# Softmax sums of a cross-attention head spread by a matrix of ones, with the reciprocal taken on the spread sums

## The chip, the cores and the metric

The kernel runs on one core of one Trainium2 chip. The metric is device time in microseconds of one execution, median of several. TensorE (PE) multiplies matrices and writes PSUM; VectorE (DVE), ScalarE (ACT) and GpSimd (POOL) work on tiles of up to 128 partitions; SyncE (SP) issues the transfers. Each engine runs its own instructions in the order in which they were written, and semaphores order the engines among each other.

## The reference

One decoder layer for four sequences of 256 rows with 512 features: self-attention (32 heads of 16), cross-attention to a context of 1601 rows (32 query heads of 128 that share 8 key and value heads), a gated low-rank feed-forward part, and a layer norm after each. The change touches the cross-attention alone:

```
scores = jnp.einsum('blkgd,bmkd->bkglm', q, k) * scale
attn = jax.nn.softmax(scores, axis=-1)
o = jnp.einsum('bkglm,bmkd->blkgd', attn, v).reshape(B, L, NHEAD * HDIM)
return o @ Wo + bo
```

## The kernel before, in words

The four sequences run one after the other. In each the self-attention comes first, then the cross-attention (some 550 us of the 720 of a sequence), then the feed-forward part. Products in the cross-attention are made in three fp32r products of high and low parts: every fp32 operand is split into a part rounded to fp32r and the rest.

In the cross-attention the scores of a head lie with the keys on the partitions and the 256 queries along the free axis: 13 tiles of 128 keys, taken two at a time in 7 steps (NSL). A hand-written pipeline runs over slots g, seven to a head: every stage has an offset, and a stage at offset k handles step s of head h in slot 7h + s + k. The offsets stand in lines 75 and 76. All engines loop over the same slots, and inside a slot the order of the stages is fixed for each engine. For head h:

- SCORE (-13): TensorE makes the scores of a step in one of two PSUM banks; ScalarE copies them to SBUF (`kept_s`, L721, L719), VectorE keeps a running maximum over the steps (`mxa`, L931, and L928 for the last one).
- MAX_TURN, MAX_COL, MAX_ROW (-6, -5, -4): TensorE turns the 512 columns of maxima into the bank `mbank` (L1220), VectorE reduces them to a column (`mcol`, L938), TensorE spreads the column over the partitions (L1228), ScalarE copies it out (`mrow`, L729).
- SHIFT (-4): GpSimd subtracts the maximum (L534). EXP (-3): ScalarE takes the exp twice, rounded to fp32r (`ph`, L739) and in fp32 into PSUM (L744). LOW (-2): VectorE takes the difference (`pl`, L949) and adds up the exps of the steps (`sua`, L953, L957). VALUE (0): TensorE weighs the values into `dn`.
- SUM_FOLD (5): GpSimd folds the two halves of the sums (`suc`, L542). SUM_COL (6): TensorE sums over the partitions into two columns of `mbank` (L1237, products of one column in fp32, four passes in the trace), VectorE takes the reciprocals of 128x2 (`rs`, L964). SUM_ROW (7): TensorE spreads these over the partitions by two transposes (L1307) into the second half of `mbank`. HEAD_SUM (7): ScalarE copies `dn` to `orw` (L754), VectorE multiplies it by the spread reciprocals (L971). HEAD_END (9): GpSimd adds the bias and splits the result for the output product (L553, L555, L557).

Slot 7 of a head is slot 0 of the next one. In slot 7 VectorE's order is: low parts of the jobs of the slot before, `pl` and `sua` of the next head, the head's normalization, the last maximum (L928) of the head after the next. Two slots later it takes that head's L938. TensorE's order in a slot is: scores, spread maxima, spread reciprocals, jobs, column sums, weighing, turned maxima.

Between the stages TensorE runs jobs, all through two PSUM banks: the K, Q, V projections and the output product O. K and V jobs fall on some heads only (a group of K jobs every four heads, a stretch of V jobs every eight), a Q job on each. ScalarE takes the high part of a job's result and VectorE the low part (L904, L909, L913) or, for O, the sum (L898). During the first sequence GpSimd also splits the weights as they arrive (L524, L526), three pieces to a head for 22 heads.

Of the kernel before, what the change touches and what calls it, by code (L numbers as in the profile page):

```python
# [36 lines left out]
P = 128  # L37
B, S, D = 4, 256, 512
DC = D // P
TB = S // P  # L40
# [35 lines left out]
MAX_TURN, MAX_COL, MAX_ROW, SUM_FOLD, SUM_COL, SUM_ROW, HEAD_SUM, HEAD_END = -6, -5, -4, 5, 6, 7, 7, 9  # L76
# [108 lines left out]
def build(nc, x, x_t, ctx_t, ws, wso, wk_in, wv_in, wq_in, wo_in, bo_s, bo_x, wb, wga, wlb, rope, consts, wk2, wv2, wq2, wo2, out, nb=B):  # L185
    with ExitStack() as ctx:
# [8 lines left out]
        identb = sb("identb", [P, P], BF16)  # L195
        maskb = sb("maskb", [P, 2, P], BF16)
# [66 lines left out]
        orw = sb("orw", [P, 2, S])  # L263
# [7 lines left out]
        suc = sb("suc", [P, S])  # L271
        mcol = sb("mcol", [P, TB])
        rs = sb("rs", [P, TB])
# [29 lines left out]
        sz_ok, sf_ok = (sem(n) for n in ("sz_ok", "sf_ok"))  # L303
        pv_mm, rd_mm, oc_ok, nm_ok, oh_ok, ot_ok = (sem(n) for n in ("pv_mm", "rd_mm", "oc_ok", "nm_ok", "oh_ok", "ot_ok"))
# [180 lines left out]
        def _(pool):  # L485
# [5 lines left out]
            pool.wait_ge(c_set, 4)  # L491
# [45 lines left out]
            def fold_sums(b, h):  # L537

                n = b * NHB + h
                pool.wait_ge(su_ok, (n + 1) * (NSL - 1))  # L540
                pool.wait_ge(sx_mm, n)
                nc.gpsimd.tensor_tensor(suc[:, :], sua[:, 0:S], sua[:, S:2 * S], ALU.add).then_inc(sf_ok, 1)  # L542

            def finish_head(b, h):
# [4 lines left out]
                o = orw[:, n % 2, :]  # L549
# [9 lines left out]
            for b in range(nb):  # L559
# [11 lines left out]
                for g in SLOTS:  # L571
                    for h in head_of(g, SUM_FOLD):
                        fold_sums(b, h)
                    for h, s in slot_of(g, SHIFT):
                        shift_scores(b, h, s)
                    for h in head_of(g, HEAD_END):
                        finish_head(b, h)
# [9 lines left out]
        def _(act):  # L587
# [17 lines left out]
            for b in range(nb):  # L605
# [142 lines left out]
                def take_heads_sum(h):  # L748

                    n = b * NHB + h  # L750
                    act.wait_ge(pv_mm, (n + 1) * NSL)
                    if n >= 2:
                        act.wait_ge(ot_ok, n)
                    nc.scalar.activation(orw[:, n % 2, :], dn[:, 0:S], ACT.Copy).then_inc(oc_ok, 1)  # L754
# [8 lines left out]
                for g in SLOTS:  # L763
                    for h in head_of(g, HEAD_SUM):
                        take_heads_sum(h)
                    for h, s in slot_of(g, SCORE):
                        keep_scores(h, s)
# [19 lines left out]
        def _(dve):  # L787
# [22 lines left out]
            for b in range(nb):  # L810
# [148 lines left out]
                def row_reciprocals(h):  # L959

                    n = b * NHB + h
                    dve.wait_ge(sx_mm, n + 1)
                    dve.wait_ge(rd_mm, n)
                    nc.vector.reciprocal(rs[:, :], mbank[:, 0:TB]).then_inc(rs_ok, 1)  # L964

                def normalize(h):
# [3 lines left out]
                    dve.wait_ge(rd_mm, n + 1)  # L970
                    nc.vector.tensor_tensor(orw[:, n % 2, :], mbank[:, S:2 * S], orw[:, n % 2, :], ALU.mult).then_inc(nm_ok, 1)  # L971
# [11 lines left out]
                for g in SLOTS:  # L983
# [6 lines left out]
                    for h in head_of(g, SUM_COL):  # L990
# [60 lines left out]
        def _(pe):  # L1051
# [3 lines left out]
            pe.wait_ge(c_set, 6)  # L1055
# [11 lines left out]
            for b in range(nb):  # L1067
# [143 lines left out]
                def turn_maxima(h):  # L1211
# [3 lines left out]
                    if n >= 2:  # L1215
                        pe.wait_ge(nm_ok, n - 1)
# [14 lines left out]
                def sum_rows(h):  # L1231

                    n = b * NHB + h
                    pe.wait_ge(sf_ok, n + 1)
                    pe.wait_ge(mr_ok, n + (2 if h + 1 < NHB else 1))
                    for tb in range(TB):
                        last = mm(mbank[:, tb:tb + 1], suc[:, tb * P:(tb + 1) * P], cst[:, C_ONE:C_ONE + 1], True, True)  # L1237
# [64 lines left out]
                def spread_reciprocals(h):  # L1302

                    n = b * NHB + h
                    pe.wait_ge(rs_ok, n + 1)
                    for tb in range(TB):
                        last = nc.tensor.transpose(mbank[:, S + tb * P:S + (tb + 1) * P], rs[:, tb:tb + 1].broadcast_to([P, P]), ident)  # L1307
                    last.then_inc(rd_mm, 1)

# [5 lines left out]
                for g in SLOTS:  # L1315
# [4 lines left out]
                    for h in head_of(g, SUM_ROW):  # L1320
                        spread_reciprocals(h)
                    for j in JOBS[g]:
                        run_job(*j)
                    for h in head_of(g, SUM_COL):
                        sum_rows(h)
# [103 lines left out]
```

## Time and profile before

| | us |
|---|---|
| median of 3 runs | 2933.26 |
| lowest and highest | 2927.9, 2936.42 |
| the profiled execution | 2936.57 |
| its span, first to last instruction | 2934.8 |

Busy time in the profile is that of the recorded instructions of an engine, as a share of the span. TensorE's ends are modelled and its products overlap each other, so for TensorE the distance from start to start says more than the duration. An idle time in brackets is that of the engine just before the instruction, with what ended it. The granted clock is that of TensorE, as a share of 2.4 GHz.

### The profile page before, as it was taken

The numbers are of one execution on the slowest core, as the hardware profiler recorded it, in microseconds if no ns is written. First come the engines' busy times: TensorE is split into PE (matmuls) and PEld (weight loads), VectorE is DVE, ScalarE is ACT, GpSimd is POOL, SyncE is SP. The second block draws the span as 40 slices with busy tenths as digits, with TensorE's granted clock in tenths as the row PEclk, the third lists the DMA queues.
The fourth block names the chain that finished last, engine by engine and source line by source line (L and its number), as shares of the span: only waits on it lengthen the run. The fifth ranks groups of instructions, "written<-read, shape, count | busy, mean of one in ns | idle before, by whom it ended". The sixth has DMA issues, their size and how long they took to land.

```text
span 2934.8 us, 60869 instructions
## 1 busy us (share of the span) xinstructions
PE 2736.7 (93%) x20784; PEld 2522.8 (86%) x20784; DVE 2034.5 (69%) x4012; ACT 1958.7 (67%) x4168; POOL 1649.8 (56%) x1678
## 2 busy tenths in 40 slices
PE   6899999999889999999889999999988999999996
PEld 4688989998569999999757999999966899999995
DVE  2367777778447877787744877777765587878785
ACT  3476676767457767676655877777756576767674
POOL 3279798957215656565711656555652265656563
PEclk8899999999999999999999999999989999999998
DMA  5446565612421212121231112212133121212113
GB/s 170 148 147 213 179 209 180 209 66 73 150 61 40 99 44 102 44 102 44 101 129 46 61 70 74 71 66 80 66 126 95 42 87 44 99 46 95 51 46 110
DMA packets 97920, 285.13 MB, mean 97 GB/s; under 512 B 9936, under 2 KB 18256, under 8 KB 94416
## 3 DMA queue, kind: packets, MB, share of 16 engines
q1 hardware_dynamic: 97616, 281.24, 28.2%
q8 instruction: 171, 2.80, 0.4%
q14 instruction: 133, 1.09, 0.1%
HBM read 237.16 MB, written 44.04 MB: 96 GB/s over the span
## 4 chain that ended last, share of the span: by engine, by line
PE 68%; issue 11%; POOL 9%; ACT 6%; DVE 4%; DMA 2%; DVEq 0%; POOLq 0%; ACTq 0%; SPq 0%
PE bank L1058 39%; PE dn L1058 13%; PE sp L1058 10%; POOL kept_s L534 4%; ACT ph L739 2%; PE bank L1124 2%; PE sp L1220 1%; POOL orw L553 1%; PE sp L1228 1%; POOL ol L557 1%; PE sp L1307 1%; DVE mcol L938 1%; ACT sp L744 1%; POOL hib L524 1%; POOL lob L526 1%
## 5 line engine op out<-in xcount | busy, mean ns | idle before, releaser
L534 POOL TENSOR_TENSOR kept_s<-kept_s,mrow 128x512 f32<-128x512 f32 (+1 forms) x896 | 1063.1, 1218 | 595.4 <-ACT mrow L729 595.2
L949 DVE TENSOR_TENSOR pl<-sp,ph 128x512 fp32r<-128x512 f32 (+1 forms) x896 | 577.8, 645 | 81.0 <-ACT sp L744 77.5
L739 ACT ACTIVATE ph<-kept_s 128x512 fp32r<-128x512 f32 (+1 forms) x896 | 534.0, 596 | 47.1 <-POOL kept_s L534 44.1
L744 ACT ACTIVATE sp<-kept_s 128x512 f32<-128x512 f32 (+1 forms) x896 | 506.0, 565 | 2.4 <-DVE sua L957 2.4
L1058 PE MATMUL dn<-ph,vh 128*128 128x256 f32 (+1 forms) x1664 | 489.8, 294 | 2.2 <-DVE pl L949 1.3
L1058 PE MATMUL dn<-ph,vl 128*128 128x256 f32 (+1 forms) x1664 | 472.1, 284 | 0.0
L1058 PE MATMUL dn<-pl,vh 128*128 128x256 f32 (+1 forms) x1664 | 471.5, 283 | 0.0
L957 DVE TENSOR_TENSOR sua<-sp,sua 128x512 f32<-128x512 f32 (+1 forms) x640 | 401.0, 627 | 0.0
L721 ACT ACTIVATE kept_s<-bank 128x512 f32<-128x512 f32 x384 | 228.6, 595 | 232.8 <-PE bank L1058 232.2
L721 ACT ACTIVATE kept_s<-sp 128x512 f32<-128x512 f32 x384 | 228.7, 595 | 192.9 <-PE sp L1058 192.6
L1058 PEld LDWEIGHTS dn<-ph,vh 128*128 128x128 f32 (+1 forms) x1664 | 317.2, 191 | 10.3 <-DVE pl L949 3.2
L1058 PEld LDWEIGHTS dn<-pl,vh 128*128 128x128 f32 (+1 forms) x1664 | 317.0, 191 | 4.1
L1058 PEld LDWEIGHTS dn<-ph,vl 128*128 128x128 f32 (+1 forms) x1664 | 317.2, 191 | 0.0
L1058 PE MATMUL bank<-wvx,ctxh 128*128 128x256 f32 (+1 forms) x1664 | 306.5, 282 | 2.5 <-DVE vl L913 2.0
L1058 PE MATMUL bank<-ctxh,wk 128*128 128x400 f32 (+1 forms) x1024 | 290.5, 346 | 3.1 <-DVE xres L888 3.1
L1058 PEld LDWEIGHTS bank<-wvx,ctxh 128*128 128x128 f32 (+1 forms) x1664 | 250.9, 184 | 6.2 <-DVE vl L913 6.2
L1058 PE MATMUL bank<-qh,kh 128*128 128x256 f32 (+1 forms) x832 | 242.2, 291 | 5.2 <-DVE ql L909 5.2
L553 POOL TENSOR_SCALAR orw<-orw,cst 128x256 f32<-128x256 f32 x128 | 118.7, 927 | 218.4 <-DVE orw L971 218.4
L1058 PE MATMUL sp<-qh,kh 128*128 128x256 f32 (+1 forms) x832 | 237.3, 285 | 0.0
L1058 PE MATMUL bank<-wvx,ctxl 128*128 128x256 f32 (+1 forms) x832 | 233.7, 281 | 0.0
L1058 PE MATMUL bank<-ql,kh 128*128 128x256 f32 (+1 forms) x832 | 232.9, 280 | 0.0
L1058 PE MATMUL bank<-qh,kl 128*128 128x256 f32 (+1 forms) x832 | 232.8, 280 | 0.0
(144 smaller groups left out, 6671.9 us busy)
## 6 DMA issues: line engine op xcount, KB each, us to landing
wqx<-wq SPq DMA_DIRECT2D x128, 512.0 KB, 3.3
wox<-wo SPq DMA_DIRECT2D x64, 1024.0 KB, 4.9
wk<-wk SPq DMA_DIRECT2D x32, 512.0 KB, 3.3
wvx<-wv SPq DMA_DIRECT2D x16, 1024.0 KB, 6.2
raw<-in_ctx_t SPq DMA_DIRECT2D x48, 200.0 KB, 2.5
wqk<-in_ws SPq DMA_DIRECT2D x17, 513.0 KB, 4.4
raw<-in_wq_in SPq DMA_DIRECT2D x32, 256.0 KB, 4.0
wq<-hib SPq DMA_DIRECT2D x32, 256.0 KB, 2.0
```

The lines of the kernel that those rows point to most:

```text
L524: nc.gpsimd.tensor_copy(hib[:, :], raw[:, r % 2, :]).then_inc(w_hi, 1)
L526: nc.gpsimd.tensor_tensor(lob[:, :], raw[:, r % 2, :], hib[:, :], ALU.subtract).then_inc(raw_free, 1)
L534: nc.gpsimd.tensor_tensor(kept_s[:, n % 2, i:z, :], kept_s[:, n % 2, i:z, :], mrow[:, n % 2, :].unsqueeze(1).broadcast_to([P, z - i, S]), ...
L553: nc.gpsimd.tensor_scalar(o, o, bias, None, ALU.add).then_inc(oh_ok, 1)
L557: nc.gpsimd.tensor_tensor(ol[:, n % 4, :], o, oh[:, n % 4, :], ALU.subtract).then_inc(ot_ok, 1)
L721: nc.scalar.activation(dst, src[:, :], ACT.Copy).then_inc(cp_ok, 1)
L739: nc.scalar.activation(ph[:, k % PH, 0:cols], src, ACT.Exp, scale=XSCALE).then_inc(ph_ok, 1)
L744: nc.scalar.activation(pbank[k % 2][:, 0:cols], src, ACT.Exp, scale=XSCALE).then_inc(pr_ok, 1)
L949: nc.vector.tensor_tensor(pl[:, k % PH, 0:cols], src, ph[:, k % PH, 0:cols], ALU.subtract).then_inc(pl_ok, 1)
L957: nc.vector.tensor_tensor(sua[:, 0:cols], src, sua[:, 0:cols], ALU.add).then_inc(su_ok, 1)
L1058: return nc.tensor.matmul(dst, lhs, rhs, start=first, stop=final)
L1124: last = nc.tensor.transpose(s_turn[:, z:z + P], pn[:, n % PNR, a:a + P], ident)
```

## The change

The column sums, the small reciprocals and their spreading fall away. Instead ScalarE takes the high part of the folded sums (`suh`, slot 6), GpSimd the low part (`sul`, slot 6), and TensorE multiplies a 128x128 square of ones by both in one accumulation of two fp32r products in slot 7: each partition of the second half of `mbank` then holds the sums of all 256 queries. VectorE takes the reciprocals of these 128x256 sums into `suc` (slot 7) and multiplies from there. The fold waits for the normalization of the head before, since `suc` is written twice a head; the turned maxima wait for the reciprocals in place of the normalization; `orw` has one buffer in place of two, and ScalarE's copy into it waits until the head before is finished.

```diff
-MAX_TURN, MAX_COL, MAX_ROW, SUM_FOLD, SUM_COL, SUM_ROW, HEAD_SUM, HEAD_END = -6, -5, -4, 5, 6, 7, 7, 9
+MAX_TURN, MAX_COL, MAX_ROW, SUM_FOLD, SUM_HIGH, SUM_LOW, SUM_ROW, HEAD_SUM, HEAD_END = -6, -5, -4, 5, 6, 6, 7, 7, 9
...
-        orw = sb("orw", [P, 2, S])
+        orw = sb("orw", [P, S])
...
+        suh = sb("suh", [P, S], F32R)
+        sul = sb("sul", [P, S], F32R)
...
+            nc.gpsimd.memset(ones[:, :].bitcast(F32), 1.0).then_inc(c_set, 1)
...
                 pool.wait_ge(su_ok, (n + 1) * (NSL - 1))
-                pool.wait_ge(sx_mm, n)
+                pool.wait_ge(nm_ok, n)
                 nc.gpsimd.tensor_tensor(suc[:, :], sua[:, 0:S], sua[:, S:2 * S], ALU.add).then_inc(sf_ok, 1)
+
+            def low_sums(b, h):
+
+                n = b * NHB + h
+                pool.wait_ge(sh_ok, n + 1)
+                nc.gpsimd.tensor_tensor(sul[:, :], suc[:, :], suh[:, :], ALU.subtract).then_inc(sl_ok, 1)
...
                     for h, s in slot_of(g, SHIFT):
                         shift_scores(b, h, s)
+                    for h in head_of(g, SUM_LOW):
+                        low_sums(b, h)
...
                     act.wait_ge(pv_mm, (n + 1) * NSL)
-                    if n >= 2:
-                        act.wait_ge(ot_ok, n)
-                    nc.scalar.activation(orw[:, n % 2, :], dn[:, 0:S], ACT.Copy).then_inc(oc_ok, 1)
+                    if n:
+                        act.wait_ge(ot_ok, n + 1)
+                    nc.scalar.activation(orw[:, :], dn[:, 0:S], ACT.Copy).then_inc(oc_ok, 1)
+
+                def high_sums(h):
+
+                    n = b * NHB + h
+                    act.wait_ge(sf_ok, n + 1)
+                    if n:
+                        act.wait_ge(nm_ok, n)
+                    nc.scalar.activation(suh[:, :], suc[:, :], ACT.Copy).then_inc(sh_ok, 1)
...
                     for h in head_of(g, HEAD_SUM):
                         take_heads_sum(h)
+                    for h in head_of(g, SUM_HIGH):
+                        high_sums(h)
...
                     dve.wait_ge(sx_mm, n + 1)
-                    dve.wait_ge(rd_mm, n)
-                    nc.vector.reciprocal(rs[:, :], mbank[:, 0:TB]).then_inc(rs_ok, 1)
+                    nc.vector.reciprocal(suc[:, :], mbank[:, S:2 * S]).then_inc(rs_ok, 1)
...
                     dve.wait_ge(oc_ok, n + 1)
-                    dve.wait_ge(rd_mm, n + 1)
-                    nc.vector.tensor_tensor(orw[:, n % 2, :], mbank[:, S:2 * S], orw[:, n % 2, :], ALU.mult).then_inc(nm_ok, 1)
+                    dve.wait_ge(rs_ok, n + 1)
+                    nc.vector.tensor_tensor(orw[:, :], suc[:, :], orw[:, :], ALU.mult).then_inc(nm_ok, 1)
...
-                    for h in head_of(g, SUM_COL):
+                    for h in head_of(g, SUM_ROW):
                         row_reciprocals(h)
...
                     if n >= 2:
-                        pe.wait_ge(nm_ok, n - 1)
+                        pe.wait_ge(rs_ok, n - 1)
...
-                    pe.wait_ge(sf_ok, n + 1)
+                    pe.wait_ge(sl_ok, n + 1)
                     pe.wait_ge(mr_ok, n + (2 if h + 1 < NHB else 1))
-                    for tb in range(TB):
-                        last = mm(mbank[:, tb:tb + 1], suc[:, tb * P:(tb + 1) * P], cst[:, C_ONE:C_ONE + 1], True, True)
+                    mm(mbank[:, S:2 * S], ones[:, :], suh[:, :], True, False)
+                    last = mm(mbank[:, S:2 * S], ones[:, :], sul[:, :], False, True)
                     last.then_inc(sx_mm, 1)
...
-                def spread_reciprocals(h):
-
-                    n = b * NHB + h
-                    pe.wait_ge(rs_ok, n + 1)
-                    for tb in range(TB):
-                        last = nc.tensor.transpose(mbank[:, S + tb * P:S + (tb + 1) * P], rs[:, tb:tb + 1].broadcast_to([P, P]), ident)
-                    last.then_inc(rd_mm, 1)
...
                     for h in head_of(g, SUM_ROW):
-                        spread_reciprocals(h)
+                        sum_rows(h)
                     for j in JOBS[g]:
                         run_job(*j)
-                    for h in head_of(g, SUM_COL):
-                        sum_rows(h)
```

## Rows read from the trace of the kernel before

**Rows 1.** Page, part 1: busy time, share of the span, instructions of each engine.

```profile
PE 2736.7 (93%) x20784; PEld 2522.8 (86%) x20784; DVE 2034.5 (69%) x4012; ACT 1958.7 (67%) x4168; POOL 1649.8 (56%) x1678
```

**Rows 2.** Windows from one L938 to the next: window, length, busy us by engine, clock, DMA.

```profile
1239.00:1253.10 14.10, 13.00 (x109) 12.49 (x108) 12.46 (x25) 12.55 (x27) 10.97 (x11) 1.00 0.12 42
1253.10:1268.50 15.40, 15.04 (x116) 14.08 (x115) 13.64 (x26) 11.96 (x26) 11.07 (x11) 1.00 0.41 145
...
1284.00:1304.80 20.80, 20.45 (x149) 20.25 (x148) 14.59 (x29) 14.33 (x30) 11.06 (x11) 1.00 0.15 48
```

**Rows 3.** Groups by line and form: count, busy us, mean ns, idle before, releaser.

```profile
L557 POOL TENSOR_TENSOR ol<-orw,oh 128x256 fp32r<-128x256 f32 x128 | 94.7, 739 | 11.0
L1307 PE MATMUL sp<-cst,rs 128*128 128x128 f32 x256 | 52.0, 285 | 28.2 <-DVE rs L964 28.2
L729 ACT ACTIVATE mrow<-sp 128x256 f32<-128x256 f32 x128 | 49.1, 383 | 11.3 <-PE sp L1228 8.1
L861 DVE RECIPROCAL rcs<-bank 128x256 f32<-128x256 f32 x16 | 28.1, 1758 | 79.4 <-PE bank L1058 79.4
```

**Rows 4.** Timeline of TensorE in a heavy piece: start, us, instruction.

```profile
1295.76 0.50 PE L1058 MATMUL sp<-cst,suc 128*128 128x1 f32 x4
1296.12 0.37 PE L1058 MATMUL dn<-ph,vh 65*128 65x256 f32 x1
1296.33 0.28 PE L1058 MATMUL dn<-pl,vh 65*128 65x256 f32 x1
1296.44 0.28 PE L1058 MATMUL dn<-ph,vl 65*128 65x256 f32 x1
...
1296.92 0.38 PE L1307 MATMUL sp<-cst,rs 128*128 128x128 f32 x2
1297.05 0.36 PE L1058 MATMUL bank<-xh,wqx 128*128 128x256 f32 x1
1297.26 0.28 PE L1058 MATMUL bank<-xl,wqx 128*128 128x256 f32 x1
```

**Rows 5.** Timeline of VectorE in three light pieces.

```profile
1248.58 0.41 DVE L971 TENSOR_TENSOR orw<-sp,orw 128x256 f32<-128x256 f32 x1
1248.91 0.41 DVE L928 TENSOR_TENSOR mxa<-bank,mxa 65x256 f32<-65x256 f32 x1
...
1249.74 0.68 DVE L949 TENSOR_TENSOR pl<-sp,ph 128x512 fp32r<-128x512 f32 x1
...
1251.88 0.69 DVE L949 TENSOR_TENSOR pl<-sp,ph 128x512 fp32r<-128x512 f32 x1 [0.87 <-ACT sp L744]
...
1253.09 0.68 DVE L938 TENSOR_REDUCE mcol<-sp 128x2 f32<-128x512 f32 x1
...
1267.34 0.69 DVE L949 TENSOR_TENSOR pl<-sp,ph 128x512 fp32r<-128x512 f32 x1 [0.63 <-ACT sp L744]
...
1277.26 0.17 DVE L964 RECIPROCAL rs<-sp 128x2 f32<-128x2 f32 x1 [0.93 <-PE sp L1058]
...
1282.76 0.69 DVE L949 TENSOR_TENSOR pl<-sp,ph 128x512 fp32r<-128x512 f32 x1 [0.69 <-ACT sp L744]
```

**Rows 6.** Timeline of TensorE in the first light piece.

```profile
1246.94 0.43 PE L1307 MATMUL sp<-cst,rs 128*128 128x128 f32 x2 [1.10 <-DVE rs L964]
...
1253.83 0.43 PE L1228 MATMUL sp<-cst,mcol 128*128 128x128 f32 x2 [0.36 <-DVE mcol L938]
```

**Rows 7.** Timeline of GpSimd in the first light piece.

```profile
1244.20 5.70 POOL L534 TENSOR_TENSOR kept_s<-kept_s,mrow 128x512 f32<-128x512 f32 x5
```

**Rows 8.** Timeline of VectorE at the end of the second sequence.

```profile
1457.36 0.41 DVE L957 TENSOR_TENSOR sua<-sp,sua 128x256 f32<-128x256 f32 x1
...
1460.15 0.42 DVE L971 TENSOR_TENSOR orw<-sp,orw 128x256 f32<-128x256 f32 x1 [0.71 <-ACT orw L754]
```

**Rows 9.** Windows, a light piece of the first sequence, columns as in rows 2.

```profile
405.90:423.40 17.50, 17.14 (x129) 16.53 (x128) 12.82 (x25) 12.04 (x26) 16.62 (x19) 1.00 0.79 287
```

**Rows 10.** Windows, a stretch of another light piece, columns as in rows 2.

```profile
1098.10:1101.50 3.40, 3.40 (x19) 3.40 (x18) 2.22 (x6) 1.92 (x5) 3.40 (x4) 0.50 0.00 0
```

## What I predict, and why

> **What bounds the kernel now.** I read the page's busy shares first: TensorE 93% busy, VectorE 69%, ScalarE 67%, GpSimd 56% [rows 1]. That looks like a kernel bound by TensorE, so a change that takes TensorE time away should be faster. The average hides two kinds of head. Cutting the second sequence from one row maximum (L938) to the next, and reading the busy time of each piece, shows it [rows 2]: a piece that holds K or V products is about 21 to 24 us long, TensorE has no hole in it and VectorE is busy 14.6 of 20.8 us. A piece without them is 14 to 15.5 us long, and VectorE is busy 12.5 of 14.1 and 13.6 of 15.4 us. In these light pieces the two engines are nearly level. Of the 31 pieces of a sequence (32 heads) 13 are heavy like the third row, 12 are light (five like the first row, four like the second, three of a third kind that starts at 1268.5 and is as long as the second), three lie between (18 us, the head after a V stretch), and three are the first and the last two.
>
> In the light pieces the timeline of VectorE shows little slack between the normalization (L971) and the next L938: one wait for ScalarE, 0.87 us in the first kind, 0.63 us in the second; the third kind has 0.93 us before the old reciprocals and 0.69 us after [rows 5]. TensorE in turn waits for VectorE there: 1.10 us before the spread reciprocals, 0.36 us before the spread maxima [rows 6]. So a light piece is a ring through VectorE, not a TensorE stream.
>
> **The change, part by part.** *TensorE, removed.* In a heavy piece, undisturbed, the four passes of the old column sums take from 1295.76 to 1296.12 us, and the product behind them is followed after 0.21 instead of the usual 0.12 us: 0.36 + 0.09 = 0.45 us. The two spreading transposes take 1296.92 to 1297.05, and again 0.09: 0.22 us. Together 0.67 us a head [rows 4]. *TensorE, added:* two products of 256 columns into one bank; the neighbours of that width start 0.12 us apart [rows 4], so 0.24 us. Net -0.43 us a head, 55 us over 128 heads if all of it counted. Bounds: -0.67 (if the two were free) and -0.2 (if each cost twice the pitch, as a restart does); I take -0.4, the pitch of the neighbouring rows.
>
> *VectorE, added.* A reciprocal of exactly this shape and source (128x256 from PSUM) is in the trace, once per projection group: 1758 ns [rows 3]; the old one of 128x2 is 0.17 us [rows 5]. The next step, the normalization, needs its result, so it can't overlap its tail as the old one's successor did. So +1.7 us a head on VectorE (at least 1.76 - 0.17 = 1.6, at most 1.8). It stands between the sums of slot 7 and the last maximum of a later head (L928), and everything queued behind it on VectorE waits: normalization, L928, the low part of a Q product, two slots of low parts and sums, L938. Behind L928 TensorE's turning of the maxima (L1220) waits, behind L938 its spreading (L1228).
>
> *ScalarE and GpSimd, added.* One copy of 128x256, as L729: 0.38 us; one subtraction as L557: 0.74 us [rows 3]. ScalarE's place for it (start of slot 6) has a wait in the heavy pieces and in the second kind of light ones; where it has none, VectorE's next need comes 0.3 us later anyway. So nothing, at most 0.3 us in five pieces a sequence. GpSimd subtracts only after the shift of slot 6, so TensorE's products now wait for a longer chain: fold, two shifts, subtraction. In the first light kind GpSimd runs its five shifts from 1244.20 in 5.70 us [rows 7], 1.24 each; the subtraction would end at about 1244.20 + 2.5 + 0.75 = 1247.45. TensorE stood at 1246.94 with the old spread there, after a wait of 1.10 [rows 6], so the new wait is 1.8 us and TensorE starts its Q products 0.7 us later than before. It doesn't add to VectorE's delay below: the reciprocal can start at 1248.58 in either case. Two more waits are new. GpSimd's subtraction waits for ScalarE's copy, and behind it stand the shifts of later slots and the end of the head; these run two slots or more ahead of their readers in sequences 2 to 4. ScalarE's copy waits for the fold, and behind it stand a copy of scores and two exps; the fold was done a slot before. I put both at nothing; if that lead is gone, each costs up to the 0.74 us of the subtraction. Loss of the double buffer of `orw` and the moved waits on `nm_ok` and `rs_ok` cost nothing: the guarded step is over a slot or more earlier.
>
> *Light pieces.* First kind: VectorE reaches the old normalization at 1248.58 [rows 5]. Now: reciprocal to 1250.34, then the normalization (0.33 to the next start), L928 and the Q low part (0.83 for both, 0.1 of it a wait) to 51.4, four operations 0.6 apart to 53.8, L938 to 54.5; TensorE's spread follows at once, before it was 1253.83 [rows 6]: +0.65 us, that is 1.7 less the 0.87 us of idle that it fills and a bit of the old reciprocal. Second kind, in the same way: 1.7 - 0.63 and some 0.2 for small gaps and the old reciprocal, +0.8. Third: 1.7 - 0.93 - 0.69 = +0.1. The three in-between pieces I put at +0.1 each, between a light and a heavy one. *Heavy pieces.* VectorE has 6 us idle and the delay goes under; TensorE's -0.4 is all that is left.
>
> *Ends of the four sequences.* There the last heads have no scores to overlap, and the steps lie in a row. Heads 29 and 30 take the whole reciprocal, +1.65 each. In the last head the way from the last sum (ends 1457.77) to the end of the normalization (1460.57) is 2.8 us [rows 8]; new: fold 0.74, copy 0.38, subtraction 0.74, products 0.24 and their drain 0.3, reciprocal 1.76, normalization 0.41 and some 0.2 for the hand-overs: 4.75, so +1.95. Together +5.25 us a sequence, with nothing beside it.
>
> *First sequence.* GpSimd also splits weights there for 22 heads and is busy 16.62 of 17.5 us in its light pieces [rows 9]; 0.74 us more a head lands on it in about 13 heads: +9.6. Its nine heavy pieces give -3.6, the last nine heads +1, the end +5.25: +12.
>
> **The sum.** Sequences 2 to 4: 13 x (-0.4) + 5 x 0.65 + 4 x 0.8 + 3 x 0.1 + 3 x 0.1 + 0.7 (the piece before the last two, like the second kind) + 5.25 = +7.8 each, +23 for three. With +12 for the first: +35 us. The profiled execution took 2936.57 us (span 2934.8), so 2971.6; it was 3.3 us over the median of the runs shown (2933.26), so I put the median at 2968.
>
> The rows give the reciprocal (1.76 - 0.17)/254 = 6.3 ns a column [rows 3, 5]. The Trainium skill (VectorE: DVE Perf Modes, First, the fixed hardware budget) says that the divide repeats eight times; an estimate from that page's 0.96 GHz is 8.3 ns a column, 2.2 us or more for 256. By it the 19 exposed reciprocals of a sequence would cost some 0.5 us more each, and the sum would be +73. The trace has the duration, so it decides.
>
> **Rivals.** *A, faster: VectorE's delay is absorbed.* The bound is taken off TensorE in every head, and the waits for the old spread (28.2 us in all [rows 3]) go with it, because VectorE's idle time in light pieces (1.6 to 1.8 us by [rows 2]) is waiting that ends earlier once TensorE runs ahead. It decides at 1.7 us: if a light piece has that much VectorE time to give, the piece falls to TensorE's demand. 2936.6 - 55 - 28 + 21 (the four ends) - 3 = 2872. For: the idle sum is about as large as the reciprocal. Against: 0.3 us pieces of it lie ahead of the reciprocal and are tied to ScalarE, and only 0.6 to 0.9 us lie behind it. The Trainium skill (Perfetto Trace Analysis, Identifying the Most-Contended Engine) has the most occupied engine to be relieved first; [rows 1] name TensorE, so by that rule this rival would be the forecast.
> *B, no change.* The light pieces come out level, and heavy pieces (-21) and ends (+21) cancel: 2933, within 9. It would take half a microsecond more absorbed in each light piece.
> *C, slower still: the longer wait for the products costs clock.* After the same wait in another light piece the granted clock was 0.50 from 1098.1 for 3.4 us, 1.2 instead of 2.4 GHz [rows 10], which costs TensorE 1.7 us. Now it waits 1.8 us there, and up to 1 us elsewhere. If eight more pieces a sequence lose it: 2968 + 32 x 1.7 = 3022. Against: where VectorE sets the pace, a slow stretch of TensorE is partly hidden.
>
> **How the numbers follow.** Forecast (+15 to +65, 2948 to 2998) 0.55; A and weaker forms of it 0.16; B 0.14; C 0.15. The range must leave out no more than 0.2: from 2915, which holds B and the weak end of A, to 3012, short of the full C. A measurement of this kernel can tell about 0.3% (9 us) from no change: slower 0.70, within 0.14, faster 0.16.
>
> **What would show it.** Right: L938 to L938 in light pieces longer by 0.6 to 0.8 us in the first two kinds and level in the third; heavy pieces 0.4 shorter; VectorE without a gap from the reciprocal to L938; from the last sum to the last normalization 4.7 us. GpSimd's new subtraction ending some 2 us after TensorE is ready in the first light kind. Wrong: light pieces that shrink (A), a reciprocal on VectorE that is shorter than 1.76 us or overlaps the normalization, products that start long after the subtraction, or a granted clock at 0.50 in most light pieces (C).

## The result, and the profile after

| | before | after |
|---|---|---|
| median, same chip | 2934.38 us | 2984.46 us |
| lowest and highest | 2927.9, 2936.42 | 2983.33, 2988.46 |
| the profiled execution, its span | 2936.57, 2934.8 | 2984.09, 2982.3 |

The changed kernel is slower: the ratio is 1.0181, 95% interval 1.0167 to 1.0196. The forecast was 2968 (2915 to 3012), with slower at 0.70. Sign and range hold; the loss is 50 us where 34 were forecast.

The page's busy shares after, the line that answers to [rows 1]:

```profile
PE 2704.2 (91%) x20272; PEld 2482.7 (83%) x20272; DVE 2244.2 (75%) x4012; ACT 1996.2 (67%) x4296; POOL 1744.1 (58%) x1807
```

TensorE has 32 us less to do, and the kernel is 48 us longer. VectorE has 210 us more, GpSimd 94. Groups by line and form, after (count, busy us, mean ns, idle before, releaser):

```profile
L984 DVE RECIPROCAL suc<-sp 128x256 f32<-128x256 f32 x128 | 223.8, 1748 | 13.6 <-PE sp L1078 13.4
L551 POOL TENSOR_TENSOR sul<-suc,suh 128x256 fp32r<-128x256 f32 x128 | 94.5, 738 | 87.9 <-ACT suh L773 87.9
...
L991 DVE TENSOR_TENSOR orw<-suc,orw 128x256 f32<-128x256 f32 x128 | 59.7, 466 | 13.3
L773 ACT ACTIVATE suh<-suc 128x256 fp32r<-128x256 f32 x128 | 52.5, 410 | 15.1 <-POOL suc L545 15.1
L1078 PE MATMUL sp<-suh,ones 128*128 128x256 f32 x128 | 44.7, 349 | 75.6 <-POOL sul L551 75.6
```

The reciprocal takes 1748 ns, as forecast. TensorE waits 75.6 us for GpSimd's subtraction, more than twice what it had waited for the small reciprocals [rows 3], and yet VectorE is idle only 13.6 us ahead of its 128 reciprocals: it is the later of the two.

Windows from one row maximum (now L959) to the next in the second sequence, columns as in [rows 2]. The first and the last line are of the first kind, the last one with a clock fall in it (a stretch at a granted clock of 0.50; 0.89 is the mean of the piece); between them stand the second kind and a heavy piece:

```profile
1405.47:1420.38 14.91, 12.91 (x106) 12.24 (x104) 14.04 (x25) 13.06 (x29) 11.70 (x12) 1.00 0.13 43
1420.38:1436.78 16.40, 14.94 (x112) 13.79 (x110) 15.20 (x27) 12.37 (x27) 11.82 (x12) 1.00 0.45 161
1304.43:1324.75 20.32, 19.71 (x143) 19.59 (x142) 16.27 (x29) 14.18 (x30) 11.75 (x12) 1.00 0.15 49
1256.39:1272.55 16.16, 14.16 (x105) 13.57 (x104) 14.08 (x25) 12.79 (x28) 11.64 (x12) 0.89 0.11 38
```

Against [rows 2]: the first kind (without a fall) grew from 14.10 to 14.91, the second from 15.40 to 16.40, the heavy piece shrank from 20.80 to 20.32. VectorE is busy 14.04 of 14.91 us where it was 12.49 of 14.10. In the light pieces it has become the busiest engine.

Timeline of VectorE in another piece of the first kind, after:

```profile
1117.50 0.68 DVE L978 TENSOR_TENSOR sua<-sp,sua 128x512 f32<-128x512 f32 x1
1118.10 1.75 DVE L984 RECIPROCAL suc<-sp 128x256 f32<-128x256 f32 x1
1119.95 0.49 DVE L991 TENSOR_TENSOR orw<-suc,orw 128x256 f32<-128x256 f32 x1
1120.37 0.41 DVE L949 TENSOR_TENSOR mxa<-bank,mxa 65x256 f32<-65x256 f32 x1
...
1122.89 0.67 DVE L978 TENSOR_TENSOR sua<-sp,sua 128x512 f32<-128x512 f32 x1
1123.48 0.67 DVE L959 TENSOR_REDUCE mcol<-sp 128x2 f32<-128x512 f32 x1
```

No line has an idle time in brackets: the 0.87 us of [rows 5] are filled, and what is left of the 1.75 us lengthens the piece.

The start-to-start distances of the row maxima give each piece its length. This table has the differences to the kernel before in us per sequence, the mean of sequences 2 to 4, for the changed kernel and for the runs below; a piece is named by the head whose maximum opens it, and the last one runs to the last O sum. The bottom line is the first sequence alone.

| pieces (heads) | forecast | after | e1 | e2 | e3 | e4 | e5 | e6 | e7 | e10 |
|---|---|---|---|---|---|---|---|---|---|---|
| first kind (1, 3, 11, 19, 27) | +3.25 | +4.20 | +5.97 | +0.21 | +1.30 | -0.49 | +4.86 | -6.77 | +4.07 | +1.40 |
| second kind (4, 12, 20, 28) | +3.2 | +3.82 | -0.37 | +2.72 | +3.79 | -0.01 | -1.49 | -2.74 | +4.55 | +3.82 |
| third kind (5, 13, 21) | +0.3 | +0.18 | -1.28 | +2.46 | +0.20 | 0.00 | -1.28 | -1.68 | +0.18 | +0.21 |
| in between (9, 17, 25) | +0.3 | +3.17 | +0.73 | +2.38 | +3.36 | +0.13 | -0.69 | -1.95 | +4.85 | +3.20 |
| 13 heavy | -5.2 | -8.54 | -8.52 | -0.66 | -9.45 | -7.04 | -7.12 | -9.43 | -8.55 | -8.55 |
| 29 to 31 | +5.95 | +7.31 | +3.07 | +7.76 | +6.88 | -0.02 | -0.30 | -1.28 | +8.44 | +7.18 |
| sum | +7.8 | +10.1 | -0.4 | +14.9 | +6.1 | -7.4 | -6.0 | -23.9 | +13.5 | +7.3 |
| first sequence | +12 | +16.9 | +12.6 | +7.4 | +2.4 | -2.7 | +10.5 | -20.2 | +17.1 | +9.0 |

(The first kind of the kernel before holds five clock falls in its 15 pieces, each some 1.5 us.)

### The profile page after: what moved, and what is told of

Same layout as the page of the kernel before. It is cut to its first block, busy times and chain, and to the rows that moved or that the text cites. A ratio compares the mean times of both kernels' runs of the same rounds, so it can differ in the third digit from the quotient of the medians.

```text
span 2982.3 us, 60102 instructions
## 1 busy us (share of the span) xinstructions
PE 2704.2 (91%) x20272; PEld 2482.7 (83%) x20272; DVE 2244.2 (75%) x4012; ACT 1996.2 (67%) x4296; POOL 1744.1 (58%) x1807
## 3 DMA queue, kind: packets, MB, share of 16 engines
q8 instruction: 167, 2.74, 0.4%
## 4 chain that ended last, share of the span: by engine, by line
PE 54%; issue 15%; DVE 13%; POOL 11%; ACT 6%; DMA 1%; DVEq 0%; POOLq 0%; SPq 0%; ACTq 0%
PE bank L1078 32%; PE dn L1078 10%; PE sp L1078 8%; POOL kept_s L537 5%; DVE suc L984 3%; DVE pl L970 3%; DVE sua L978 3%; ACT ph L750 2%; PE bank L1144 2%; DVE mcol L959 1%; PE sp L1248 1%; POOL orw L562 1%; POOL lob L529 1%; POOL sul L551 1%; POOL suc L545 1%
## 5 line engine op out<-in xcount | busy, mean ns | idle before, releaser
L755 ACT ACTIVATE sp<-kept_s 128x512 f32<-128x512 f32 (+1 forms) x896 | 506.4, 565 | 13.6 <-DVE sua L978 13.6
L1078 PE MATMUL dn<-ph,vh 128*128 128x256 f32 (+1 forms) x1664 | 482.9, 290 | 7.2 <-DVE pl L970 7.2
L984 DVE RECIPROCAL suc<-sp 128x256 f32<-128x256 f32 x128 | 223.8, 1748 | 13.6 <-PE sp L1078 13.4
L1078 PE MATMUL sp<-ql,kh 128*128 128x256 f32 (+1 forms) x832 | 233.1, 280 | 0.0
```

Of the source, the lines that this page charges most:

```text
L755: nc.scalar.activation(pbank[k % 2][:, 0:cols], src, ACT.Exp, scale=XSCALE).then_inc(pr_ok, 1)
L984: nc.vector.reciprocal(suc[:, :], mbank[:, S:2 * S]).then_inc(rs_ok, 1)
L1078: return nc.tensor.matmul(dst, lhs, rhs, start=first, stop=final)
```

## The experiments

The theory at the outset was the prediction's: VectorE's reciprocal is the price, TensorE's gain counts in the heavy pieces alone. Its rival: the price is the longer chain from fold over ScalarE's copy and GpSimd's subtraction to TensorE's products. The medians of before on the same chip were 2931.67 (e1 to e4), 2931.9 (e5 to e8) and 2932.35 us (e9 to e11).

**e1: a copy in place of the reciprocal.**

```diff
-nc.vector.reciprocal(suc[:, :], mbank[:, S:2 * S]).then_inc(rs_ok, 1)
+nc.vector.tensor_copy(suc[:, :], mbank[:, S:2 * S]).then_inc(rs_ok, 1)
```

> The changed kernel with one instruction replaced: VectorE copies the 128x256 sums from PSUM to `suc` instead of taking their reciprocals, so the heads are multiplied by their sums and not divided; all waits, the folded chain and the products stay. Theory (VectorE's long reciprocal is the price): VectorE gets about 1.3 us a head back, light pieces go down by 0.7 to 1.0 us to about their length before, the four ends by about 1.3 us in each of three heads, the first sequence by some 5 us: 2984 falls by 50 to 90 us, to 2895 to 2935, and below the kernel before if the TensorE gain of the heavy pieces is then left over. Rival (the longer chain over GpSimd to TensorE's products is the price): nothing in that chain changes, so the time stays within 15 us of 2984.

Measured 2952.32 us, ratio 1.0066 (1.0044 to 1.0088). It fell by 32 us, too little for the theory and twice what the rival allowed. The table shows where both fail: second and third kind fell below their length before, as the theory has it, but the first kind grew (11 of its 15 pieces have a clock fall). Groups by line in e1 show one thing more:

```profile
L991 DVE TENSOR_TENSOR orw<-suc,orw 128x256 f32<-128x256 f32 x128 | 91.3, 713 | 13.3
```

The normalization takes 713 ns (466 in the kernel after, 0.41 us in [rows 5]). The first finding leads to e5 and e6, the second to e7, e9 and e10.

**e2: the kernel before with one reciprocal more.**

```diff
+more = sb("more", [P, S])
...
+nc.vector.reciprocal(more[:, :], mbank[:, S:2 * S]).then_inc(mo_ok, 1)
 nc.vector.tensor_tensor(orw[:, n % 2, :], mbank[:, S:2 * S], orw[:, n % 2, :], ALU.mult).then_inc(nm_ok, 1)
```

> The kernel before with one instruction added: before each normalization VectorE takes reciprocals of 128x256 values of PSUM into a spare tile that nobody reads. Column sums, small reciprocals and transposes stay. Theory: the light pieces grow as in the changed kernel (0.8 to 0.95 us in the first two kinds), each end by about 5 us, the heavy pieces stay as before: 2934 plus 60 to 85, 2994 to 3020, longer than the changed kernel by its heavy-piece gain of about 8 us a sequence. Rival (the chain): the added instruction fills VectorE's idle time, less than 15 us over 2934.

Measured 2992.94 us, ratio 1.0207 (1.0183 to 1.0230): +61, just short of the span given and far from the rival's. Windows of e2, first kind, second kind, heavy:

```profile
1101.17:1115.75 14.58, 13.41 (x110) 12.62 (x108) 13.83 (x25) 12.73 (x28) 10.99 (x11) 1.00 0.12 46
1115.75:1131.87 16.12, 15.32 (x116) 14.16 (x114) 15.12 (x27) 12.04 (x26) 11.07 (x11) 1.00 0.43 159
1298.31:1319.10 20.79, 20.18 (x147) 20.06 (x146) 16.19 (x29) 14.06 (x29) 11.02 (x11) 1.00 0.15 46
```

The heavy piece shown is 20.79 us, as in [rows 2] to 0.01: there a reciprocal of 1.75 us costs nothing. The second kind grew by 0.7, the ends by 7.8 in all. Of the first kind no piece has a clock fall any more, which gives back what the reciprocal takes there (+0.21 in five).

**e3: no low part.**

```diff
-for h in head_of(g, SUM_LOW):
-    low_sums(b, h)
...
-pe.wait_ge(sl_ok, n + 1)
+pe.wait_ge(sh_ok, n + 1)
...
-mm(mbank[:, S:2 * S], ones[:, :], suh[:, :], True, False)
-last = mm(mbank[:, S:2 * S], ones[:, :], sul[:, :], False, True)
+last = mm(mbank[:, S:2 * S], ones[:, :], suh[:, :], True, True)
```

> The changed kernel without the low part of the sums: GpSimd's subtraction and the second product are left out, and the products wait for ScalarE's copy; the sums are those of the rounded part alone. The reciprocal of 128x256 stays. Theory: little in sequences 2 to 4 (TensorE's waits for the subtraction go, VectorE's ring does not; at most 1 to 2 us a sequence from a product less in the heavy pieces, and 1 us at each end), 5 to 12 us back in the first sequence where GpSimd is full: 2984 falls by 10 to 25, to 2960 to 2975. Rival (the chain): the price goes with GpSimd's subtraction, the time comes back to 2940 or below.

Measured 2960.31 us, ratio 1.0099 (1.0078 to 1.0119): 24 us back, near the upper end of what the theory gave. By the traces 14.5 us of it lie in the first sequence, and 4 us in each other one. There most of it is in the first kind, 14.79 in place of 14.91 without a fall, and no falls; the second kind keeps all of its price:

```profile
1089.73:1104.52 14.79, 13.24 (x105) 12.14 (x103) 13.96 (x24) 12.95 (x29) 11.02 (x11) 1.00 0.17 42
1104.52:1120.91 16.39, 14.62 (x111) 13.67 (x109) 15.21 (x27) 12.36 (x27) 11.06 (x11) 1.00 0.46 161
```

In the first sequence the clock falls are gone as well, so its 14.5 us are not GpSimd's work alone (see the first sequence in the section on the prediction). The chain thus has a price too, but more than half of the loss (29 us) stays without it.

**e4: the new way on the heads of heavy pieces only.**

```diff
+def square(h):
+    return h % 8 in (1, 5, 6, 7) and h < 26
...
-sum_rows(h)
+(sum_rows if square(h) else spread_reciprocals)(h)
```

(and on the other engines in the same way: column sums, small reciprocals and a normalization from PSUM for the rest)

> A mixture: the new way only for the heads whose reciprocal falls in a piece with K or V products (heads 1, 5, 6, 7 of every eight, up to 25: 13 a sequence), the old column sums, small reciprocals and transposes for the other 19. Theory: the heavy pieces keep their gain of 0.4 to 1.0 us each, light pieces and ends are as before, and the first sequence is about level: 6 to 8 us a sequence less than the kernel before, 2900 to 2915. Rival (the chain, or single-buffered `orw` as a price of its own): no faster than the kernel before, 2930 or more.

Measured 2915.02 us, ratio 0.9943 (0.9923 to 0.9962): faster than both kernels, by 17 us over the one before, at the upper edge of the expectation. Windows of e4, first kind, second kind, heavy:

```profile
1088.17:1102.19 14.02, 12.92 (x109) 12.40 (x108) 12.40 (x24) 12.49 (x27) 10.98 (x11) 1.00 0.13 41
1102.19:1117.65 15.46, 15.10 (x117) 14.14 (x116) 13.70 (x26) 12.04 (x26) 11.06 (x11) 1.00 0.43 143
1278.48:1298.80 20.32, 19.96 (x145) 19.76 (x144) 16.27 (x29) 14.43 (x31) 11.78 (x12) 1.00 0.15 47
```

Light pieces as before, the heavy one 20.32 as after: gain and price of the change sit in different pieces, and can be had apart. It also clears the single buffer of `orw`, which e4 has.

**e5: no reciprocal and no copy; the normalization reads PSUM.**

```diff
-nc.vector.reciprocal(suc[:, :], mbank[:, S:2 * S]).then_inc(rs_ok, 1)
...
-dve.wait_ge(rs_ok, n + 1)
-nc.vector.tensor_tensor(orw[:, :], suc[:, :], orw[:, :], ALU.mult).then_inc(nm_ok, 1)
+nc.vector.tensor_tensor(orw[:, :], mbank[:, S:2 * S], orw[:, :], ALU.mult).then_inc(nm_ok, 1)
```

> The changed kernel without any reciprocal and without the copy that stood in for it: VectorE multiplies the heads straight from the sums in PSUM (the output is multiplied and not divided by them). Theory (two prices: VectorE's reciprocal with what its result in SBUF brings, and the chain over GpSimd to the products, each bounding other light pieces): the normalization is 0.41 to 0.43 us in all 128 heads again; second and third kind at or below their length before (15.4 and below 15.0), in-between pieces level; the first kind stays at 14.3 without and 16.1 with a clock fall, because TensorE waits for GpSimd there; ends near those before plus 1 us. 2925 to 2945. Rival (the reciprocal alone is the price): first kind back at 13.9 to 14.05 too, 2905 to 2918.

Measured 2927.32 us, ratio 0.9976 (0.9963 to 0.9990), as the theory of two prices had it. The first kind stays long without any reciprocal: 14.4 to 14.6 us without and 16.1 with a fall, where it had 13.9 to 14.05 before. One such piece of e5 (13.88 before, 14.66 after), then timelines in it of TensorE and of VectorE:

```profile
918.22:932.59 14.37, 12.02 (x99) 11.42 (x98) 12.31 (x24) 12.07 (x26) 11.69 (x12) 1.00 0.12 38
```


```profile
926.37 0.39 PE L1076 MATMUL sp<-suh,ones 128*128 128x256 f32 x1 [1.52 <-POOL sul L551]
```

```profile
928.84 0.48 DVE L930 SCALAR_TENSOR_TENSOR ql<-bank,cst,qh 128x256 fp32r<-128x256 f32 x1 [0.54 <-ACT qh L715]
...
931.38 0.69 DVE L970 TENSOR_TENSOR pl<-sp,ph 128x512 fp32r<-128x512 f32 x1 [0.87 <-ACT sp L755]
```

TensorE waits 1.52 us for GpSimd, its Q products and scores come that much later, and VectorE, which has no reciprocal to do now, idles 0.54 and 0.87 us for what comes out of them.

**e6: as e5, and no low part** (the edits of e3 and e5 together).

> The same without GpSimd's subtraction and the second product (the low part of the sums is left out as well, the output is multiplied by the sums). Theory of two prices: with both gone the first kind falls to 14.0 or below and TensorE's clock falls there go; the pieces with K and V products keep their 0.5 to 1.1 us: 40 us or more below the kernel it was cut from, 2885 to 2900. Rival (the chain is no price of its own): within 15 us of the kernel with the subtraction.

Measured 2849.01 us, ratio 0.9713 (0.9696 to 0.9731), 36 us below the span given. Windows of e6, first and second kind:

```profile
1066.24:1079.45 13.21, 12.73 (x104) 11.95 (x103) 12.31 (x23) 12.72 (x28) 11.00 (x11) 1.00 0.14 47
1079.45:1094.19 14.74, 14.39 (x112) 13.63 (x111) 13.55 (x25) 12.37 (x27) 11.09 (x11) 1.00 0.44 150
```

Without the reciprocal the changed kernel is 57 us shorter, without the subtraction 24, without both 135. The 54 us that the two don't add up to are the sign of two arms that run beside each other: take one away and the other ends last. The first kind without a fall shows it: 13.2 us with neither arm (e6), 14.6 with the chain alone (e5), 14.8 with the reciprocal alone (e3), 14.9 with both (after). A part of the 54 us is clock: in the first sequence, up to its last piece, the granted clock is 0.50 for 41 us in e5, 31 after and 3 in e6; the two parts were not separated. I had left the arms out of the span for e6; with both gone the light pieces are 0.6 to 0.9 us shorter than before and in the first kind nearly TensorE's own stream (12.73 of 13.21).

**e7: the subtraction ahead of the shift.**

```diff
+for h in head_of(g, SUM_LOW):
+    low_sums(b, h)
 for h, s in slot_of(g, SHIFT):
     shift_scores(b, h, s)
-for h in head_of(g, SUM_LOW):
-    low_sums(b, h)
```

> The changed kernel with one move: in slot 6 GpSimd subtracts the low part of the sums before it shifts the scores, and not after. Nothing is left out. Theory: the products can start about 1.2 us earlier in the first light kind, the clock falls there become fewer, second kind and ends of heads 29 and 30 stay (VectorE's reciprocal): 2965 to 2978, as without the low part. Rival (GpSimd's order doesn't matter, or its wait for ScalarE's copy now delays the shifts): 2980 to 2995.

Measured 2997.28 us, ratio 1.0217 (1.0198 to 1.0236): slower, against the theory. Timelines of e7 in the first kind, GpSimd, then VectorE:

```profile
1121.12 4.50 POOL L537 TENSOR_TENSOR kept_s<-kept_s,mrow 128x512 f32<-128x512 f32 x4
```

```profile
1123.09 1.75 DVE L984 RECIPROCAL suc<-sp 128x256 f32<-128x256 f32 x1
1124.94 0.96 DVE L991 TENSOR_TENSOR orw<-suc,orw 128x256 f32<-128x256 f32 x1
1125.83 0.41 DVE L949 TENSOR_TENSOR mxa<-bank,mxa 65x256 f32<-65x256 f32 x1
```

GpSimd's shifts end at 1125.62; the normalization, 0.42 us elsewhere, ends 0.28 us later, at 1125.90. In the kernel after the shifts end at 1120.16, early in the normalization, which takes 0.49 and ends at 1120.44, again 0.28 later:

```profile
1116.90 3.26 POOL L537 TENSOR_TENSOR kept_s<-kept_s,mrow 128x512 f32<-128x512 f32 x3
```

That makes +0.5 us in the first kind. (It also had no clock falls there, as expected, but lost the gain again.) The rival had named another cause, shifts that come late and the exps behind them; e9 and e10 tell these apart.

**e9 and e10: the reciprocals written to PSUM,** in e9 with the subtraction where the change has it, in e10 ahead of the shift as in e7.

```diff
-nc.vector.reciprocal(suc[:, :], mbank[:, S:2 * S]).then_inc(rs_ok, 1)
+nc.vector.reciprocal(mbank[:, S:2 * S], mbank[:, S:2 * S]).then_inc(rs_ok, 1)
...
-nc.vector.tensor_tensor(orw[:, :], suc[:, :], orw[:, :], ALU.mult).then_inc(nm_ok, 1)
+nc.vector.tensor_tensor(orw[:, :], mbank[:, S:2 * S], orw[:, :], ALU.mult).then_inc(nm_ok, 1)
...
-pe.wait_ge(rs_ok, n - 1)
+pe.wait_ge(nm_ok, n - 1)
```

> The changed kernel with the reciprocals written back to PSUM, over the sums, and read from there by the normalization (the turned maxima wait for the normalization again). Nothing is left out. Theory (the normalization is long only where its two operands both lie in SBUF and GpSimd works): all 128 normalizations at 0.41 to 0.43 us; in the changed kernel 14 are longer, 12 of them in the first sequence, so little is to be had: 2970 to 2984. Rival (the length comes from the values or the place in the order): 14 long ones again.

> The same with GpSimd's subtraction ahead of the shift, as in the kernel with the early low part (2997), where 63 normalizations were long because GpSimd's shifts came to lie beside them. Theory: with the reciprocals in PSUM no normalization is long; the first light kind goes from 15.2 to 15.4 back to about 14.7 without its clock falls, the second from 16.6 to 16.4: 2958 to 2972, so the early subtraction is then a gain of 10 to 20 over the late one. Rival (the early subtraction costs by delaying shifts and exps): 2985 to 3000 as before.

e9 measured 2987.51 us, ratio 1.0187 (1.0167 to 1.0206), 3.5 us above the span given; e10 2968.83 us, ratio 1.0127 (1.0107 to 1.0147), as expected. Groups by line, e7 and then e10:

```profile
L991 DVE TENSOR_TENSOR orw<-suc,orw 128x256 f32<-128x256 f32 x128 | 85.6, 669 | 13.3
```

```profile
L991 DVE TENSOR_TENSOR orw<-sp,orw 128x256 f32<-128x256 f32 x128 | 54.3, 425 | 13.4
```

One operand's place takes the mean from 669 to 425 ns and the time from 2997 to 2969 us. Late shifts and exps, the rival, are out as the cause of e7's loss: e10 has GpSimd's order of e7 and is faster than the kernel after. In e9 the place alone brings nothing, because in the change itself only 14 of 128 normalizations are over 0.5 us. With it, the early subtraction gains 16 to 19 us: the first kind is 14.65 or 14.83 with no fall in 15 pieces, and the second keeps its price (+3.82).

**e8: the old way in the last three heads.**

```diff
+def square(h):
+    return h < NHB - 3
```

(otherwise as e4)

> The changed kernel with the old way (column sums, small reciprocals, transposes) for the last three heads of each sequence. Theory: the last two pieces of a sequence return to their length before, 1.8 and 5 us shorter: 27 us in four sequences, 2950 to 2964; pieces of other heads as in the changed kernel. Rival (the ends hide the reciprocal behind the feed-forward part's loads): less than 10 us gained.

Measured 2957.42 us, ratio 1.0088 (1.0071 to 1.0105): 27 us below the changed kernel, as forecast. The last two pieces are back at their length before (12.42 and 24.7 us), the pieces of sequences 2 to 4 ahead of them as after.

**e11: one fp32 product of the folded sums.**

```diff
-mm(mbank[:, S:2 * S], ones[:, :], suh[:, :], True, False)
-last = mm(mbank[:, S:2 * S], ones[:, :], sul[:, :], False, True)
+last = mm(mbank[:, S:2 * S], ones[:, :].bitcast(F32), suc[:, :], True, True)
```

(with ScalarE's copy and GpSimd's subtraction left out, which are not needed then)

> The changed kernel with one fp32 product of ones and the folded sums, in place of ScalarE's copy, GpSimd's subtraction and the two fp32r products. Nothing is left out. Theory: the chain is as short as without the low part, so first light kind about 14.7 and no clock falls, first sequence about 595 to 600; the reciprocal's price stays (second kind 16.4, ends); four passes of 256 columns take 0.5 us of TensorE in place of 0.24, so the heavy pieces gain 0.2 us over the kernel before in place of 0.48: 2965 to 2980. Rival (the chain is no price): 2990 to 3000 for the longer passes.

Measured 2973.36 us, ratio 1.0135 (1.0111 to 1.0158), as expected. A heavy window of e11:

```profile
1293.92:1314.47 20.55, 19.94 (x143) 19.77 (x141) 16.25 (x28) 13.86 (x29) 11.02 (x11) 1.00 0.14 47
```

The heavy piece is 0.23 us longer than with the two fp32r products and still 0.25 shorter than before; the first kind is 14.8 without falls and the first sequence 601.4 us in place of 612.8. The split into high and low, with its chain over two engines, gained less on TensorE than it cost elsewhere.

## Why the prediction was right, and where its terms were off

- **What bounds the kernel** (two kinds of pieces, a ring through VectorE in the light ones): right. e2 shows it alone: 1.75 us more of VectorE cost 0.00 in the heavy piece shown and 0.7 to 0.8 in second and third kind. (Three of the 13 heavy pieces, those of heads 7, 15 and 23, are 17.4 to 17.5 us long and not 21 to 24; TensorE is as full in them.) Rival A is out, and with it, for the span as a whole, what the Trainium skill (Perfetto Trace Analysis, Identifying the Most-Contended Engine) would have had relieved first: TensorE got 32 us less to do (2704.2 us, [rows 1] 2736.7) and the time rose. In the heavy pieces, where TensorE is the bound, its relief counted. And e6 shows that the gain it hoped for is there, 83 us under the kernel before, once neither new arm is in the way.
- **The reciprocal** (1758 ns from the nearest row): measured 1748. The estimate of 8.3 ns a column from eight repeats in the Trainium skill (VectorE: DVE Perf Modes, First, the fixed hardware budget) is not borne out: (1748 - 166)/254 = 6.2 ns a column.
- **TensorE's -0.4 a heavy piece**: four of them shrank by 0.48, three by 0.39, three by 0.85; e4, with in-between pieces left as they are, gives 7.04/13 = 0.54. The working from the rows, 0.43, is near what pieces like that of its row gave (0.48); taken for all 13 it was a quarter short. Why the pieces that open with heads 8, 16 and 24 gain 0.85 is open. After the V stretch another 0.98 in place of 0.4 is a shift: the piece ahead of it, put at +0.1, grew by 1.06. The two together are -5.37 against -4.9 forecast.
- **Light pieces**: second kind +0.95 for +0.8, third +0.06 for +0.1. First kind 0.78 to 0.87 for 0.65 in pieces without a fall before or after.
- **GpSimd's subtraction ends some 2 us after TensorE is ready** (1.8): TensorE's idle time there is 1.60 us. That it "doesn't add to VectorE's delay" holds: with the reciprocal in place, e3 shortens such a piece by 0.1 us. What the step missed is the reverse, that without the reciprocal this wait would cost nearly as much (14.6 us in e5 against 14.8 in e3). Where no clock falls, the price of the change in the first kind is not one cause but the longer of two.
- **The ends** (+5.25, the part of 29 to 31 that lies behind piece 29): measured 1.84 + 4.62 = +6.5. The way from the last sum to the last normalization in the second sequence was put at 4.75 us, and is 5.2. Timelines after, VectorE, then GpSimd, then TensorE:

```profile
1481.79 0.40 DVE L978 TENSOR_TENSOR sua<-sp,sua 128x256 f32<-128x256 f32 x1
1485.14 1.76 DVE L984 RECIPROCAL suc<-sp 128x256 f32<-128x256 f32 x1 [2.94 <-PE sp L1078]
1487.00 0.42 DVE L991 TENSOR_TENSOR orw<-suc,orw 128x256 f32<-128x256 f32 x1
```

```profile
1482.27 0.73 POOL L545 TENSOR_TENSOR suc<-sua 128x256 f32<-128x256 f32 x1 [2.03 <-DVE sua L978]
1483.53 0.72 POOL L551 TENSOR_TENSOR sul<-suc,suh 128x256 fp32r<-128x256 f32 x1 [0.53 <-ACT suh L773]
```

```profile
1484.30 0.58 PE L1078 MATMUL sp<-suh,ones 128*128 128x256 f32 x1 [1.03 <-POOL sul L551]
1484.68 0.42 PE L1078 MATMUL sp<-sul,ones 128*128 128x256 f32 x1
```

 From the last sum (1482.19) to the reciprocal are 2.95 us, forecast 2.6: the products start 0.38 apart, not 0.12. TensorE ran at half clock there:

```profile
1481.00:1485.20 4.20, 3.07 (x12) 2.48 (x11) 1.25 (x4) 1.97 (x3) 1.45 (x2) 0.50 0.45 183
```

 The term went by rows at full clock. The rest is head 30, +1.65 forecast. It took +1.45 in the third sequence, and +2.63 in the second and fourth, where the last piece holds a clock fall ahead of its last sum (0.50 from 1466.5 us in the second) that it did not hold before; in the third it held one before, too. So most of what the ends cost beyond the forecast goes with the clock.
- **The first sequence** (+12): +16.9, and here the step of the prediction is not borne out as it stands. It had GpSimd's 0.74 us land in 13 heads; the runs show a part that is clock. Windows of the first sequence from the first row maximum to the last, in before, after, e3 and e10:

```profile
155.20:725.50 570.30, 544.42 (x4135) 526.55 (x4133) 432.17 (x807) 407.53 (x842) 464.07 (x473) 0.99 0.49 163
155.30:738.50 583.20, 536.89 (x4014) 517.66 (x4012) 485.38 (x806) 417.28 (x872) 487.65 (x503) 0.97 0.47 159
152.50:722.30 569.80, 527.52 (x3984) 503.59 (x3982) 480.98 (x807) 415.57 (x872) 466.58 (x473) 1.00 0.48 163
152.70:727.20 574.50, 535.03 (x4015) 513.90 (x4013) 480.00 (x806) 417.94 (x872) 485.18 (x503) 0.98 0.48 162
```

 The granted clock is at 0.50 there for 17 us before, 31 after, none in e3 and 18 in e10. e10 leaves GpSimd the subtraction (busy 485 us, 488 after) and comes to +9.0 for the whole sequence; e9, which differs from it in nothing but the order of GpSimd's work, comes to +17.2 with 33 us at 0.50. So the 14.5 us that e3 takes away are not GpSimd's work alone: some 8 us of the +16.9 go with the longer wait and the clock falls that come with it, a cost that the step did not have. How much of the other 9 is GpSimd's fullness is open.
- **Rival B** asked for half a microsecond more absorbed in each light piece; none was, and the ends cost more.
- **Rival C, clock falls**: in the first kind hardly more often than before. Of its 15 pieces in sequences 2 to 4 five fell before and six after; each fall costs some 1.3 to 1.5 us. Elsewhere C has a part in it: over the whole span TensorE is at a granted clock of 0.50 for some 48 us more than before (mean clock 0.968, before 0.976), 14 of them in the first sequence ahead of its last piece and 28 in the last pieces of the four, where TensorE is partly idle. The same wait falls in one piece and not in another, here two after, the wait and then what follows:

```profile
966.00:968.00 2.00, 0.40 (x4) 0.14 (x2) 2.00 (x4) 2.00 (x6) 2.00 (x3) 1.00 0.00 0
968.00:971.40 3.40, 3.40 (x17) 3.40 (x18) 3.30 (x5) 1.73 (x5) 3.06 (x3) 0.53 0.02 5
1115.00:1117.00 2.00, 0.39 (x3) 0.13 (x2) 1.93 (x4) 2.00 (x6) 2.00 (x4) 1.00 0.02 4
1117.00:1120.40 3.40, 3.39 (x28) 3.40 (x29) 3.30 (x5) 2.05 (x6) 3.16 (x3) 1.00 0.18 34
```

 TensorE is busy 0.40 and 0.39 of 2.00 us, and the granted clock is then 0.53 in one and 1.00 in the other. From start to start this wait is 1.9 us after, 1.12 in e10 and below 0.4 in e3 and e11: none of the last three fell; in e1 and e5, where it is 1.9 and no reciprocal follows, 11 and 9 of 15 did. e2 has the wait of before (1.38) and no fall, so the length alone doesn't decide; what does is open. That the first kind fell hardly more often after was therefore luck as far as these runs tell.
- **The normalization** (0.33 us to the next start, at no cost): the row it came from reads PSUM [rows 5]; the change has both operands in SBUF, and 14 of 128 took over 0.5 us. e9 shows that this cost the change nothing.

## What to carry to other kernels

Cut the time into pieces that repeat and price a change in each kind: the same 1.75 us on VectorE cost nothing in one and nearly all of it in another, and the fastest version with all the work in it used the new way only where the relieved engine was the bound (2915 against 2932 and 2984). When a change lays two longer ways beside each other, taking either one away shows less than its price (57 and 24 of 135 us): take both before saying what each is worth. Moving work to another engine to save a product (a split into high and low parts) is to be weighed against the plain longer product, which here was 11 us better. And compare the granted clock of two runs stretch by stretch before a difference is put down to one engine's work.

## What the runs showed of the hardware that was not expected

The 128x256 normalization on VectorE stretches while GpSimd works on SBUF, if both its operands lie in SBUF. It takes 0.41 to 0.43 us in all 128 heads with one operand in PSUM (before, e5, e9, e10), but 466 ns on average after, 669 in e7 and 713 in e1 with both in SBUF. Each of the 14 after that took over 0.5 us ends 0.28 to 0.29 us behind the GpSimd instruction that ran when it began (a split of weights in 12 of them, a shift in two), as the timelines of e7 and of the kernel after show for a shift. The Trainium skill (SBUF — State Buffer, Who interferes with whom) says that an instruction of VectorE with two SBUF inputs contends with one of GpSimd that reads SBUF, and (Summary: rules for kernel authors, on the same page) that the second to issue waits until the first is done. The trace agrees (0.96 against 0.42 us), and moving one operand to PSUM took it away. The change's new place of the reciprocals, SBUF, should have been weighed for this in the prediction; for the change itself it cost nothing (e9), for e7 it decided.

An fp32 product of 128x256 by a square of ones cost 0.23 us more of a heavy piece than two fp32r products (20.55 against 20.32 us), and a reciprocal of that shape takes the same time into PSUM (1757 ns in e9) as into SBUF (1748).
